# Third layer's attention: the batch loop is written out, the next batch's keys are projected ahead of the output products, and transposes stand between the passes of scores

## What was changed

The loop over batches is a Python loop on TensorE, ScalarE and VectorE (GpSimd keeps its loop), so that semaphore values there are constants except inside the loop over the two middle turns. The groups have a new order: keys 0 to 3 first, then queries 0 and 1. From the second batch on, TensorE projects these four key groups, with the last transposed inverse after the second of them, and only then does the output products of the batch before. VectorE adds that output after its share of the four groups. The banks of the first seven groups are chosen for that. The first two units' scores stand between the last four value groups on TensorE, and their exponentials between the copies of these on ScalarE. In each unit the high pass of the scores of unit u + 2 stands after the first transpose of unit u, and the low pass after the second.

```diff
-        others = [*range(2, HP), *range(2 * HP + 2, GROUPS)]
-        order = [0, 1]
-        for n, g in enumerate(range(HP, 2 * HP + 2)):
-            order += [g, others[n]]
-        order += others[HP + 2:]
-        place = {g: n for n, g in enumerate(order)}
+        def q_group(hp):
+            return hp
+
+        def k_group(hp):
+            return HP + hp
+
+        def v_group(n):
+            return 2 * HP + 2 + n
+
+        AHEAD_OF_Y = 4
+        FIRST_SCORES = 24
+        order = [*map(k_group, range(4)), q_group(0), q_group(1), 2 * HP, 2 * HP + 1,
+                 v_group(0), k_group(4), q_group(2), v_group(1), k_group(5), q_group(3), v_group(2), k_group(6),
+                 q_group(4), v_group(3), k_group(7), q_group(5), v_group(4), q_group(6), v_group(5), q_group(7),
+                 *map(v_group, range(6, 10))]
+        assert sorted(order) == list(range(GROUPS))
         act_upto = [sum(act_takes(h) for h in order[:n + 1]) for n in range(GROUPS)]
         dve_upto = [sum(dve_takes(h) for h in order[:n + 1]) for n in range(GROUPS)]
-
-        def values_out(g):
+        Y_BANK = 6
+
+        def bank_of(b, n):
+
+            if n < 7:
+                return ((4, 5, 6, 7, 0, 1, 2) if b == 0 else (3, 0, 1, 2, 4, 5, 7))[n]
+            return (3 + n - 7) % 8
...
-                with pe.Fori(0, B) as b:
-                    hold(pe, in_ready, b + 1)
+                for b in range(B):
...
-                    for n, g in enumerate(order):
-                        if n >= 8:
-
-                            bank_copied(n - 8)
-                        elif n == 7:
-
-                            hold(pe, batch_done, b + 1)
-                        elif n == 4:
+                    def bank_free(n):
+                        before = [m for m in range(n) if bank_of(b, m) == bank_of(b, n)]
+                        if before:
+                            group_copied(before[-1])
+                        elif bank_of(b, n) == Y_BANK and b > 0:
+
+                            hold(pe, batch_done, b)
+                        elif b == 0 and n == 4:
                             pe.wait_ge(*norm.ready(B - 1))
...
-                    def scores(turn, u):
-                        n = b * BU + turn * U + u
+                    def output(b):
+
+                        hold(pe, divided, 1 + 2 * (b * HP + HP))
+                        for i in range(NT):
+                            for hp in range(HP):
+                                ins = nc.tensor.matmul(ps[:, Y_BANK, i * P:(i + 1) * P], heads_outT[:, hp, i * P:(i + 1) * P],
+                                                       w["l2x_wo"][:, hp, :], start=(hp == 0), stop=(hp == HP - 1))
+                        ins.then_inc(y_ready, 1)
+
+                    def score_pass(turn, u, part):
                         pair, i, j = u // PU, u % PU // 2, u % 2
-                        if u % PU == 0:
+                        if u % PU == 0 and part == 0:
                             hold(pe, q_placed, (b * HP + turn * 2 + pair + 1) * PARTS)
-
-                        hold(pe, expd, n + 1)
-                        for part, q in enumerate((q_high, q_low)):
-                            for keys in (slice(0, SEQ), slice(SEQ, EVEN_KEYS)):
-                                ins = nc.tensor.matmul(S(u, keys), q[:, pair, j, i * P:(i + 1) * P],
-                                                       k_stack[:, (turn * 2 + pair) * 2 + j, keys], start=(part == 0), stop=(part == 1))
-                        ins.then_inc(scored, 1)
+                        for keys in (slice(0, SEQ), slice(SEQ, EVEN_KEYS)):
+                            ins = nc.tensor.matmul(S(u, keys), (q_high, q_low)[part][:, pair, j, i * P:(i + 1) * P],
+                                                   k_stack[:, (turn * 2 + pair) * 2 + j, keys], start=(part == 0), stop=(part == 1))
+                        if part == 1:
+                            ins.then_inc(scored, 1)
+
+                    def first_scores(u):
+                        hold(pe, expd, b * BU + u + 1)
+                        score_pass(0, u, 0)
+                        score_pass(0, u, 1)
...
-                    def turn_probs(turn, u, first):
+                    def turn_and_score(turn, u, first, last):
                         n = b * BU + turn * U + u
+
                         hold(pe, expd, 2 + n + 1)
                         for c in range(CH):
+                            if 1 <= c <= 2:
+                                ahead(lambda turn, u: score_pass(turn, u, c - 1), turn, u + 2, last)
...
-
-                    hold(pe, act_copied, b * ACT_OUT + act_upto[GROUPS - 5])
-                    hold(pe, dve_copied, b * DVE_OUT + dve_upto[GROUPS - 5])
-                    scores(0, 0)
-                    scores(0, 1)
-                    hold(pe, act_copied, b * ACT_OUT + ACT_OUT)
-                    hold(pe, dve_copied, b * DVE_OUT + DVE_OUT)
+                    def last_inverse(b):
+                        hold(pe, divided, 1 + 2 * (b * HP + HP - 1) + 1)
+                        turn_inverse(TURNS - 1, 1, 1, b)
+
+                    hold(pe, in_ready, b + 1)
+                    for n in range(AHEAD_OF_Y):
+                        if b > 0 and n == AHEAD_OF_Y // 2:
+                            last_inverse(b - 1)
+                        project_group(n)
+                    if b > 0:
+                        output(b - 1)
+                    for n in range(AHEAD_OF_Y, GROUPS):
+                        if n == FIRST_SCORES:
+                            hold(pe, act_copied, b * ACT_OUT + act_upto[FIRST_SCORES - 3])
+                            hold(pe, dve_copied, b * DVE_OUT + dve_upto[FIRST_SCORES - 3])
+                            first_scores(0)
+                        elif n == FIRST_SCORES + 1:
+                            group_copied(FIRST_SCORES - 2)
+                            group_copied(FIRST_SCORES - 1)
+                            first_scores(1)
+                        project_group(n)
 
                     def body(turn, first, last):
                         for u in range(U):
-                            ahead(scores, turn, u + 2, last)
-                            turn_probs(turn, u, first)
+                            if first and u < 2:
+
+                                hold(pe, act_copied, b * ACT_OUT + ACT_OUT - (2 if u == 0 else 0))
+                            turn_and_score(turn, u, first, last)
                             if u >= 2 and u % 2 == 0:
                                 sums(turn, u // 2 - 1)
                             elif u == 0 and not first:
...
-                            hold(pe, divided, 1 + 2 * (b * HP + turn * 2 + 1) + 1)
-                            turn_inverse(turn, 1, 1)
 
                     turns(pe, body)
-
-                    hold(pe, divided, 1 + 2 * (b * HP + HP))
-                    for i in range(NT):
-                        for hp in range(HP):
-                            ins = nc.tensor.matmul(ps[:, Y_BANK, i * P:(i + 1) * P], heads_outT[:, hp, i * P:(i + 1) * P],
-                                                   w["l2x_wo"][:, hp, :], start=(hp == 0), stop=(hp == HP - 1))
-                    ins.then_inc(y_ready, 1)
+                last_inverse(B - 1)
+                output(B - 1)
...
-                with act.Fori(0, B) as b:
-                    def place_queries(slot, hp, part):
+                for b in range(B):
...
-                        source = qT[a:z, hp, :] if isinstance(hp, int) else qT[a:z, bass.ds(hp, 1), :].rearrange("p o n -> p (o n)")
-                        nc.scalar.copy(q_high[c:y, slot, j, :], source).then_inc(q_high_ready, 1)
-
-                    for n, g in enumerate(order):
-                        if not act_takes(g):
-                            continue
+                        nc.scalar.copy(q_high[c:y, hp, j, :], qT[a:z, hp, :]).then_inc(q_high_ready, 1)
+
+                    def project_copies(n, g):
...
-                        if HP <= g < HP + 4:
-
-                            if g == HP:
-                                hold(act, dve_copied, b * DVE_OUT + dve_upto[1])
-                            for part in range((g - HP) % 2 * 2, (g - HP) % 2 * 2 + 2):
-                                place_queries((g - HP) // 2, (g - HP) // 2, part)
...
-                    exponentials(0, 0)
+                    with_queries = 0
+                    for n, g in enumerate(order):
+                        if not act_takes(g):
+                            continue
+                        project_copies(n, g)
+                        if n > order.index(q_group(1)) and with_queries < 4:
+
+                            if with_queries == 0:
+                                hold(act, dve_copied, b * DVE_OUT + dve_upto[order.index(q_group(1))])
+                            for part in (0, 1):
+                                place_queries(with_queries // 2, with_queries % 2 * 2 + part)
+                            with_queries += 1
```

(85 more changed lines are left out.)

## The computation

```python
x = layer_norm(image_embeds, ln1_g, ln1_b)       # the context, 77 tokens
l = layer_norm(latents, ln2_g, ln2_b)            # the stream, 512 tokens
q = l @ Wq
kv = jnp.concatenate([x, l], axis=1) @ Wkv       # 589 keys and values
k, v = jnp.split(kv, 2, axis=-1)
q, k, v = (to_heads(q), to_heads(k), to_heads(v))        # 16 heads of 64
w = jnp.einsum('bhqd,bhkd->bhqk', q * scale, k * scale)
w = jax.nn.softmax(w, axis=-1)
out = jnp.einsum('bhqk,bhkd->bhqd', w, v)
out = out.transpose(0, 2, 1, 3).reshape(B, S_lat, INNER)
return out @ Wo                                  # added to x, times a gate
```

## Baseline

| what | value |
|---|---|
| time, median of 3 runs | 2053.43 us (2048.7 to 2053.75) |
| the profiled execution's own time | 2055.26 us |
| its span in the profile | 2053.4 us |
| mean granted TensorE clock | 0.934 |
| TensorE matmuls busy | 1795.3 us (87%) |
| TensorE weight loads busy | 1322.8 us (64%) |
| VectorE busy | 1284.3 us (63%) |
| ScalarE busy | 1044.3 us (51%) |
| output products of this stage, first and last start | 954.8 and 1490.0 us |

### Its profile

How to read it: one execution, slowest core, us unless ns; L and a number is a source line. 1 busy time by engine, 2 the same in 40 slices (tenths; PEclk the granted TensorE clock), 3 DMA queues, 4 the chain that set the end, 5 groups by cost and what they waited for, 6 DMA issues and landing times. The chain is left out here.

```text
span 2053.4 us, 45283 instructions
## 1 busy us (share of the span) xinstructions
PE 1795.3 (87%) x13820; PEld 1322.8 (64%) x13820; DVE 1284.3 (63%) x2903; ACT 1044.3 (51%) x2165; POOL 690.9 (34%) x648
## 2 busy tenths in 40 slices
PE   5679889888999997998999899899969979999654
PEld 3557655687888894886687588678745633333554
DVE  5633477528988886664665566466488777776432
ACT  4133356236666655553755555465437526666322
POOL 2000011026777763451353255235221031120065
PEclk9879989889999998999999999999989969999777
DMA  2300000000000000000000000000030000000022
GB/s 72 141 1 0 0 1 0 1 1 1 1 2 1 1 1 1 2 1 3 1 1 1 2 2 0 3 2 1 2 112 0 1 0 1 1 1 1 1 61 61
DMA packets 18806, 25.07 MB, mean 12 GB/s; under 512 B 2043, under 2 KB 15807, under 8 KB 17855
## 3 DMA queue, kind: packets, MB, share of 16 engines
q1 hardware_dynamic: 17599, 20.66, 2.9%
q0 software_dynamic: 1024, 2.10, 0.4%
HBM read 17.64 MB, written 5.11 MB: 11 GB/s over the span
## 5 line engine op out<-in xcount | busy, mean ns | idle before, releaser
L2060 DVE TENSOR_REDUCE l2x_neg_max<-ps 128x1 f32<-128x589 f32 x256 | 195.6, 765 | 168.5 <-PE ps L1868 166.8
L1436 POOL TENSOR_TENSOR l1f_sums<-l1f_sim 128x2048 f32<-128x2048 f32 x64 | 238.4, 3736 | 104.7 <-DVE l1f_chosen L1585 88.9
L1469 PE MATMUL ps<-l1f_diagonal,l1f_chosen 128*128 128x128 f32 x2048 | 239.6, 277 | 24.5 <-DVE l1f_chosen L1585 15.2
L1469 PEld LDWEIGHTS ps<-l1f_diagonal,l1f_chosen 128*128 128x128 f32 x2048 | 234.5, 193 | 35.5 <-DVE l1f_chosen L1585 18.1
L2009 ACT COPY l2x_probsT<-ps 128x256 f32<-128x256 f32 x256 | 95.8, 374 | 218.8 <-PE ps L1896 217.5
L1896 PE MATMUL ps<-ident,product_keys 128*128 128x128 f32 (+1 forms) x1280 | 200.4, 280 | 6.3 <-DVE l2x_probsT L2066 4.3
L2001 ACT ACTIVATE product_keys<-ps,l2x_neg_max 128x589 f32<-128x589 f32 x256 | 194.3, 759 | 5.8 <-DVE l2x_neg_max L2060 4.1
L1789 POOL TENSOR_TENSOR l2x_q_low<-early_experts,l2x_q_high 64x512 fp32r<-64x512 f32 x128 | 163.3, 1276 | 97.1 <-ACT l2x_q_high L1975 71.4
L2659 DVE TENSOR_REDUCE l3f_neg_max<-ps 128x2 f32<-128x1024 f32 x128 | 153.7, 1223 | 62.8 <-PE ps L2542 59.0
L1585 DVE SCALAR_TENSOR_TENSOR l1f_chosen<-l1f_sums,l1f_top,ps 128x1024 f32<-128x1024 f32 x128 | 157.5, 1271 | 33.5 <-ACT ps L1533 32.7
L1913 PE MATMUL ps<-l2x_probsT,product_keys 128*64 128x128 f32 (+1 forms) x2560 | 168.3, 277 | 6.6 <-ACT l2x_probsT L2009 3.4
(11 more groups left out here) (439 smaller groups left out, 3435.8 us busy)
## 6 DMA issues: line engine op xcount, KB each, us to landing
early_experts<-in_l0f_w SPq DMA_DIRECT2D x2, 1024.0 KB
early_experts<-in_l3f_w SPq DMA_DIRECT2D x1, 2048.0 KB, 7.6
product_keys<-in_l3f_w SPq DMA_DIRECT2D x1, 2048.0 KB, 12.5
sorted_rows<-zeros SPq DMA_DIRECT2D x1, 1472.0 KB, 16.4
l3m_rows<-sorted_rows SPq DMA_DIRECT2D x4, 320.0 KB, 4.7
product_keys<-in_l1f_wq SPq DMA_DIRECT2D x1, 1024.0 KB, 7.1
product_keys<-in_l1f_wqT SPq DMA_DIRECT2D x1, 1024.0 KB, 9.0
sorted_y<-l3m_y SPq DMA_DIRECT2D x2, 512.0 KB, 3.2
```

What stands on the lines that cost most here:

```text
L1436: nc.gpsimd.tensor_tensor(sums[:, n % SUM_SLOTS].rearrange("p h (i j) -> p h i j", i=K), sim[:, t % 2, h:h + 2, :].unsqueeze(3).broadcast_ ...
L1469: ins = nc.tensor.matmul(TURNED[:, c * P:(c + 1) * P], chosen[:, n % CHOSEN_SLOTS, h % 2, c * P:(c + 1) * P], diagonal[:, t % 2, h, :], st ...
L2060: nc.vector.tensor_reduce(neg_max[:, u % 2:u % 2 + 1], S(u), AX.X, ALU.max, negate=True).then_inc(maxed, 1)
```

## Measured

About level: a run takes 0.45% more time than it did.

The changed kernel takes 2060.22 us (median of 8, 2056.24 to 2064.93), the one before 2051.08 us in the same comparison (median of 8): a ratio of 1.0045, interval 1.0027 to 1.0064. The profiled execution took 2057.91 us, its span is 2056.1 us, its mean granted clock 0.938.

What follows compares the result with a forecast made beforehand. TensorE was taken as nearly full inside a batch; between batches a serial boundary, then ScalarE, sets the pace. 2053.4 - 42 (boundaries) - 2 (first batch) - 8 (constants) = 2001 us, 8 in 10 between 1980 and 2025.

Steps and rivals of the forecast that it cites:

- The failed step: In TensorE's units: moving transposes between the two passes of scores leaves the number of weight loads unchanged, cost taken as zero.
- The rival that the prediction named: In the units: late row maxima and copies make TensorE wait 0.25 us in 256 units, 64 us, 2065 us; chance slower 0.04.
- The gain in the gaps between batches: Between batches: ScalarE casts four key groups early, so steady scores resume 14 us earlier, three times, 42 us.
- Three pieces of the term: Between batches: output products end about 962 or 965, ScalarE resumes 1.5 us later, then 18.4 us copies, 1.9 us exponentials.
- The granted clock: Output products between batches: end about 962 at full clock or 965 at the lower one.
- Waits for constants: Inside batches, first and last turn: constants replace register waits, estimated 8 us gained over four batches, other lines included.

## Review

### Why the prediction was wrong

The main cause of the slower time is the move of the transposes between the two passes of scores. Made alone in the kernel before, it took the time from 2049.55 to 2085.39 us (ratio 1.0175). Taken out of the changed kernel, it left 2026.02 us (ratio 0.9879 to the kernel before, where the changed kernel has 1.0045). The rest of the change taken together is a gain of 24 us, though one part of it, the first scores between the value groups, costs time.

- **The failed step: "The transposes between the passes leave the number of loads as it is; I take zero for them".** The sum counted TensorE's work and not its waits. The order of the work costs nothing by itself: with VectorE's copy put ahead of its row maximum, and TensorE's order left as changed, the loops (first to last sums of a batch) took 124.4 us a batch, as with the scores ahead (124.1), though 12.8 us of the wait were left. The long waits are what costs: transposed pieces share three banks in turn, and where an inverse stands between two units, the next unit's first transpose may only write once VectorE has copied the previous unit's. With the scores ahead of it, about 0.7 us of work covers that wait. Behind it they cover nothing, and the copy itself comes later, behind a row maximum of later scores. In the trace TensorE waits 37.7 us for that copy instead of 4.3. The loops cost 133.3 us a batch instead of the 124.1 with the scores put back ahead: 37 us over four batches.
- **The rival that the prediction named was the right mechanism.** It let late row maxima and copies of VectorE cost TensorE 0.25 us in each of 256 units, 64 us. Measured were 37 us, 0.14 us a unit, and unevenly: the wait shows at 64 places, 0.85 to 1.08 us at 32 of them, mostly 0.2 us at the rest. The price of 0.25 us came from no row, and ending slower got a chance of 0.04. That the rival's 2065 us lie near the measured 2060 is partly luck: its wait was put too high, and the gain in the gaps that it was set against too high as well. The kernel before already showed this wait, 12 times and up to 0.6 us, so there was no slack at those places.
- **The gain in the gaps between batches was oversized: 14 us a gap were forecast, 42 in all; the gaps gave 17.8.** A gap goes from the start of a batch's last sums to the next batch's first sums. Three pieces of the term failed. The output products ended 11.4 us after the copy of the last sums began (957.6 to 969.0) and not 10, since the key groups push them back. ScalarE's next cast came at 971.56, 14.0 us after that start and not 11.6, behind two query groups and the context's keys on TensorE. And ScalarE did not work on without a hole: from there to the end of its last value copy it took 24.8 us and not 20.3, of which it idled 4.51 in one piece, while the last four value groups stood behind first scores that waited for VectorE's copies. With the scores ahead of the transposes again, the gaps were 42.7 us on average; with the first scores also behind all value groups they were 40.7, of which 0.9 us is the placement, by the gap where both ran at full clock. Moving only the query casts later gained nothing (43.4 us): the idle time moved to later keys. What bounds the gap in the end was not found. Without any keys ahead the gaps were 45.4 us, so the overlap with the output products brings 2.7 us a batch on average and 3.8 in the gap at full clock, less than the 4.7 us of casts that it hides.
- **The granted clock was left open, and it is part of the gain.** The prediction let the output products run at either clock. They took 7.31 us at a granted clock of 1.00 in each of the three gaps. Before, they took 10.00 us at 0.74 in the first, 7.38 us at 1.00 in the second and 10.04 us at about 0.73 in the third, so some 5 of the 17.8 us are this clock. It is not shown that the key groups brought it: with the passes of scores alone moved, and the output products ahead of all groups, they took 7.38 us at 1.00, and with no keys ahead in the new order 7.41 us at 1.00. And 990 to 994 us ran at 0.57, so part was given back inside the same gap:

```profile
990.00:994.00 4.00, 4.00 (x9) 2.17 (x8) 1.45 (x2) 1.43 (x3) 0.00 (x0) 0.57 0.00 0
```

- **Waits for constants: 8 us were forecast, about 11 came.** With the scores ahead in both kernels the loops fell from 127.0 to 124.1 us a batch. The turns show where, here in the second batch. Eight pairs of units took 32.87 us in the first turn before and 32.01 with constants. In the second turn, where both kernels wait for registers, they took 33.02 and 33.03. From the third turn's first sums to the last turn's, already partly with constants, they took 33.14 and 32.60, and the last seven pairs 27.87 and 26.54.

Summed from the traces, four loops and three gaps: -11 us for the constants and the straight code, +37 for the moved transposes, -18 for the gaps, +8 in all; the medians differ by 9, with an interval of 6 to 13.

### What to carry to other kernels

Before moving an instruction that waits for another engine ahead of independent work, look at what covers its wait now: on an in-order queue that work is the cover. A wait that already shows a little in the trace before has no slack there, and a move ahead of its cover is likely to be paid; where the order must be kept, put the copy that is waited for ahead of work that nobody awaits yet. When work is pulled ahead to start an idle engine earlier, follow that engine to its next idle stretch: here ScalarE idled 7.74 us and 4.51 us in such stretches, and of the 42 us hoped for 17.8 were gained.

The Trainium skill, in "Perfetto Trace Analysis", section "Optimization Strategy", reads a gap that repeats on the engine that should be full as a possible sign of too little SBUF or PSUM. The trace agrees that the wait is for a bank of PSUM: three banks take the transposed pieces, and the wait is 0.85 us and more at 32 places. But more banks were not tried here: a change of order on either engine alone took away the lost time, with TensorE's wait down from 37.7 to 1.7 us and 2026.02 us by TensorE's order, and to 12.8 us and 2030.31 us by VectorE's.

### What the runs showed of the hardware that was not expected

Waiting for constants instead of registers, with the loop over batches written out, saved 0.86 us in a first turn and 1.33 us in a last one (27.87 to 26.54 us for seven pairs of units). Visible waits for other engines are only part of that: in the first turn they fell from 0.3 us to nothing, in the last from 1.7 to 1.0 us. The two effects, constants and straight code, were not taken apart. One doubled wait of TensorE a unit went too, but it went in the second turn as well, which took the same time (33.02 and 33.03 us).

Pulling work ahead of the output products was not needed for their full clock: the kernel before ran them below full clock in three of its four batches (10.00, 7.38, 10.04 and 9.01 us), while the changed kernel and all six variants ran them at 1.00 in every batch (7.31 to 7.41 us), among them the variant that left the batch loop and the groups as they were. What made the difference is not shown.
